# An attention kernel's TensorE program: the loops over pairs of heads written out, and the causal weighted sum of a key tile issued as one piece

### What does this kernel compute?

```python
# first attention: causal
logits = jnp.einsum('bhqd,bhkd->bhqk', q, k) * scale
logits = jnp.where(causal_mask, neg, logits)
attn = _softmax(logits, axis=-1)
out = jnp.einsum('bhqk,bhkd->bhqd', attn, v)
...
# second attention: not causal
score = jnp.einsum('bhqd,bhkd->bhqk', q, k) / np.sqrt(HEAD_DIM).astype(np.float32)
weights = jax.nn.softmax(score, axis=-1)
context = jnp.einsum('bhqk,bhkd->bhqd', weights, v)
```

### Which lines change?

Two things in TensorE's program, and nothing on the other engines. First, the loop over seven rounds is gone: all 32 pairs of each attention are written out in a row. With that the two pieces of a pair's last weighted sum move: the first still follows the first slot of the next pair, the second now follows its second slot. Second, in the causal attention `weigh` does the whole width of a key tile in one piece, between the two slots, and nothing after the second slot. So a causal key tile has at most four matmuls of up to 512 columns in place of up to eight of up to 256.

```diff
@@ -1136,6 +1136,8 @@
 
                 def weigh(p, u, kt, half):
 
+                    if at.causal and half:
+                        return
                     if half == 0:
                         pe.wait_ge(at.exp_done.handle, at.exp_done.at(p, sum(map(len, at.steps[:kt + 1]))))
                         if kt == 0:
@@ -1143,7 +1145,7 @@
                             pe.wait_ge(at.ctx_evac.handle, at.ctx_evac.at(p, 0))
                     n, j0 = at.width[kt]
                     for par in range(2):
-                        lo, hi = max(j0[par], 2 * half), 2 * half + 2
+                        lo, hi = (j0[par], 4) if at.causal else (2 * half, 2 * half + 2)
                         if lo >= hi:
                             continue
                         stop = kt + 1 == TB or at.width[kt + 1][1][par] >= hi
@@ -1153,7 +1155,7 @@
                             last = pe.matmul(pv[32 * k:32 * k + 32, lo * P:hi * P], Vop[u][:, kt, a, :],
                                              by_head(Pr[kt % 4])[:, a, c:c + (hi - lo) * P], start=kt == 0 and half == 0,
                                              stop=stop, tile_position=(0, 32 * k), skip_group_check=True)
-                    if half:
+                    if at.causal or half:
                         last.then_inc(at.pv_done.handle, 1)
 
                 def side_by_side(p, u, kt, a, ahead, last_pair=False):
@@ -1163,29 +1165,34 @@
                         if ahead is not None:
                             maxima(*ahead, kt, a, half)
 
-                def pair(it, u, ahead, ahead_next, last):
-
-                    p = it * RING + u
-                    later = lambda n: (it + (u + n) // RING, (u + n) % RING)
-                    second = later(2) if ahead else None
-                    third = later(3) if ahead_next else None
+                def pair(p):
+
+                    u = p % RING
+                    ahead = (p + 2) // RING, (p + 2) % RING
+                    if p + 2 >= PAIRS:
+                        ahead = None
+                    last = p == PAIRS - 1
                     for kt in range(TB):
                         if kt:
-                            side_by_side(p, u, kt, 0, second, last)
+                            side_by_side(p, u, kt, 0, ahead, last)
                             weigh(p, u, kt - 1, 0)
-                        side_by_side(p, u, kt, 1, second, last)
+                        elif p:
+                            weigh(p - 1, (u - 1) % RING, TB - 1, 0)
+                        side_by_side(p, u, kt, 1, ahead, last)
                         if kt:
                             weigh(p, u, kt - 1, 1)
+                        elif p:
+                            weigh(p - 1, (u - 1) % RING, TB - 1, 1)
                         if kt == TURN and not last:
                             turn_maxima(p + 1, (u + 1) % 2, at.exp_done.at(p, at.before[None] + 1))
-                    if third is not None:
-                        s = at.loaded[third[1]]
-                        pe.wait_ge(s.handle, s.at(third[0], 16 * LOADS))
+                    third = (p + 3) // RING, (p + 3) % RING
+                    if p + 3 < PAIRS:
+                        pe.wait_ge(at.loaded[third[1]].handle, at.loaded[third[1]].at(third[0], 16 * LOADS))
+                    else:
+                        third = None
                     if not last:
                         pe.wait_ge(at.mrow_ready.handle, at.mrow_ready.at(p + 1, 32))
                         side_by_side(p + 1, (u + 1) % RING, 0, 0, third)
-                    weigh(p, u, TB - 1, 0)
-                    weigh(p, u, TB - 1, 1)
 
                 for u in range(2):
                     s = at.loaded[u]
@@ -1200,11 +1207,10 @@
                 pe.wait_ge(at.loaded[2].handle, at.loaded[2].at(0, 16 * LOADS))
                 pe.wait_ge(at.mrow_ready.handle, at.mrow_ready.at(0, 32))
                 side_by_side(0, 0, 0, 0, (0, 2))
-                with pe.Fori(0, PAIRS // RING - 1) as it:
-                    for u in range(RING):
-                        pair(it, u, True, True, False)
-                for u in range(RING):
-                    pair(PAIRS // RING - 1, u, u < 2, u < 1, u == RING - 1)
+                for p in range(PAIRS):
+                    pair(p)
+                weigh(PAIRS - 1, RING - 1, TB - 1, 0)
+                weigh(PAIRS - 1, RING - 1, TB - 1, 1)
 
 
             with pe.Fori(0, ROUNDS) as it:
```

### Where does the old version spend its time?

How to read it: one execution, slowest core, us unless ns; L and a number is a source line. 1 busy time by engine, 2 the same in 40 slices (tenths; PEclk the granted TensorE clock), 3 DMA queues, 4 the chain that set the end, 5 groups by cost and what they waited for, 6 DMA issues and landing times.

```text
span 1915.8 us, 43755 instructions
## 1 busy us (share of the span) xinstructions
PE 1555.1 (81%) x14368; PEld 640.0 (33%) x14376; DVE 1344.5 (70%) x1884; ACT 1162.8 (61%) x2355; POOL 170.5 (9%) x416
## 2 busy tenths in 40 slices
PE   3588988898999489747975699999999999975655
PEld 2344444444444244334432122222222222213332
DVE  3656767676674344664456798999989989907776
ACT  4346767676676232243223398898988989973444
POOL 4300000000010000020001000000000000000000
PEclk9669989899897679977996699999999999997878
DMA  4421111111110300032003111111101101021000
GB/s 109 144 46 35 33 33 32 35 30 34 28 39 11 92 1 1 1 47 54 0 0 45 23 30 25 29 27 24 32 25 30 26 24 32 15 51 45 10 12 22
DMA packets 104540, 63.63 MB, mean 33 GB/s; under 512 B 69600, under 2 KB 85168, under 8 KB 104336
## 3 DMA queue, kind: packets, MB, share of 16 engines
q1 hardware_dynamic: 100976, 57.46, 12.6%
q0 software_dynamic: 1616, 1.89, 0.4%
q10 hardware_dynamic: 1744, 1.45, 0.3%
HBM read 40.03 MB, written 19.92 MB: 31 GB/s over the span
## 4 chain that ended last, share of the span: by engine, by line
PE 62%; DVE 13%; SPq 9%; issue 7%; ACT 5%; DMA 3%; ACTq 1%; DVEq 0%; POOL 0%; POOLq 0%
PE bank L1153 21%; PE bank L1131 18%; PE bank L1280 3%; PE wide L1266 3%; SPq L443 3%; PE bank L1266 3%; SPq L404 3%; DVE negm L898 3%; PE wide L1099 2%; ACT Pr L677 2%; SPq L402 2%; DVE st L815 2%; DVE qk L881 2%; PE wide L1046 2%; DMA Qop<-mst 1%
## 5 line engine op out<-in xcount | busy, mean ns | idle before, releaser
L898 DVE TENSOR_REDUCE negm<-wide 128x1 f32<-128x1024 f32 (+3 forms) x896 | 952.7, 1104 | 201.5 <-PE wide L1080 145.6
L677 ACT ACTIVATE Pr<-bank 128x512 f32<-128x512 f32 (+3 forms) x1792 | 883.3, 552 | 219.3 <-PE bank L1080 106.4
L1131 PE MATMUL bank<-Qop,Kop 51*128 51x512 bf16 (+3 forms) x1984 | 572.7, 357 | 71.8 <-issue 44.1
L1099 PE MATMUL wide<-Kop,Qop 48*128 48x512 bf16 (+3 forms) x1792 | 553.9, 386 | 49.1 <-DVE negm L898 40.9
L1153 PE MATMUL bank<-Pr,Vop 128*32 128x256 f32 (+1 forms) x6912 | 563.5, 390 | 6.7 <-ACT Pr L677 4.5
L1131 PEld LDWEIGHTS bank<-Qop,Kop 51*128 51x128 bf16 x1984 | 146.6, 95 | 426.2 <-ACT Pr L677 312.1
L1153 PEld LDWEIGHTS bank<-Pr,Vop 128*32 128x32 f32 x6912 | 146.5, 110 | 245.5 <-issue 129.2
L1099 PEld LDWEIGHTS wide<-Kop,Qop 48*128 48x128 bf16 x1792 | 126.6, 95 | 106.3 <-DVE negm L898 80.9
L1046 PE MATMUL wide<-ident,xn 128*128 128x128 f32 x128 | 30.3, 422 | 107.7 <-DVE xn L833 107.7
L1080 PE MATMUL bank<-masks,identb 64*128 64x128 bf16 (+1 forms) x512 | 105.6, 214 | 0.0
L1080 PE MATMUL wide<-masks,identb 64*128 64x128 bf16 (+1 forms) x512 | 105.2, 214 | 0.0
(11 more groups left out here) (212 smaller groups left out, 1590.8 us busy)
## 6 DMA issues: line engine op xcount, KB each, us to landing
ctxT<-cst SPq DMA_DIRECT2D x256, 18.0 KB
scr_0q<-parts SPq DMA_DIRECT2D x4, 768.0 KB, 4.0
scr_0k<-parts SPq DMA_DIRECT2D x4, 768.0 KB, 5.3
Qop<-scr_0q SPq DMA_DIRECT2D x64, 48.0 KB
Kop<-scr_0k SPq DMA_DIRECT2D x64, 48.0 KB
scr_1q<-parts SPq DMA_DIRECT2D x64, 48.0 KB, 2.3
scr_1k<-parts SPq DMA_DIRECT2D x64, 48.0 KB, 2.3
Qop<-scr_1q SPq DMA_DIRECT2D x64, 48.0 KB
```

The costliest lines, as they stand in the source:

```text
L677: act.activation(by_head(Pr[kt % 4])[:, a, c:c + n], at.bank[e][:, 0:n], ACT.Exp)\
L898: dve.tensor_reduce(negm[u % 2][:, heads[0]:heads[-1] + 1, qt], src, AX.X, ALU.max, negate=True)\
L1099: last = pe.matmul(w[:, 0:m], Qop[u][rows, tok(qt)], Kop[u][rows, c:c + m], start=True, stop=not diag)
L1131: last = pe.matmul(at.bank[e][:, c:c + n[par]], Kop[u][rows, tok(kt)], q, start=True, stop=not diag)
```

### How fast was the old version?

| what | value |
|---|---|
| time before, median of 3 runs | 1913.63 us (1911.79 to 1918.27) |
| the profiled execution: time, span | 1917.38 us, 1915.8 us |
| mean granted TensorE clock | 0.874 of full |
| busy share of the span: PE, DVE, ACT | 81%, 70%, 61% |
| exponentials (L677, ACT) | 1792, 552 ns each in the mean |
| reductions of the maxima (L898, DVE) | 896, 1104 ns each in the mean |
| weighted sums (L1153, PE) | 6912 matmul records, 563.5 us busy |
| scores (L1131, PE) | 1984 records, 572.7 us busy |
| causal attention: first to last copy of a pair's sums | 137.6 to 639.6 us of the span |
| other attention: the last copy | 1712.4 us of the span |

### What was predicted before the run?

TensorE sets the pace around its jumps and in causal attention; elsewhere VectorE and ScalarE are as full. 1913.6 - 52 + 16 + 8 = 1886 us, 8 times in 10 between 1862 and 1908.

### Did it help?

Change in run time: +1.9%.

| | before | changed |
|---|---|---|
| median | 1915.95 us (1911.79 to 1918.41) | 1952.37 us (1940.37 to 1963.74) |
| ratio, 95% interval | | 1.019 (1.012 to 1.027) |
| profiled execution: span | 1915.8 us | 1962.2 us |

The kernel became slower by 1.9%; 1886 us had been forecast. The profiled execution of the changed kernel is the slowest of its four (1963.7 us; the others took 1960.0, 1944.8 and 1940.4 us), so totals are taken from the medians and only the sizes inside the kernel from its trace.

A forecast was written before the change was run, and what follows sets the result against it.

The forecast's parts named there:

- 52 us saved at the jumps: Both attentions: removing TensorE's twelve backward loop jumps, 31 and 21 us over their neighbours, saves 52 us, all on the path.
- 16 us lost in the causal attention: Causal attention: one-piece sum nets 1 us lost a pair, about half absorbed by a DMA wait; 0.5 us x 32.
- 8 us lost by the moved piece: Non-causal attention: ScalarE's context copy waits some 0.5 us longer; 0.2 to 0.3 us reaches the 18.57 us period.
- VectorE's own jump leaves no gap, so I expect nothing of ScalarE's: Loop jumps: no stall expected from ScalarE's own jump, since VectorE's shows no gap; no time counted for it.
- the forecast of 31 us there: Non-causal attention: six pairs across a jump, 24.51 us against 18.57, together exceed their neighbours by 31 us.
- 21 us forecast: Causal attention: six pairs across a jump, 19.46 us against 15.14, together exceed their neighbours by 21 us.
- the second slot's scores come late and ScalarE starves: Causal attention: scores behind the whole sum cost ScalarE 0.2 us in each of eight key tiles, against 0.56 saved.
- the wait for the DMA of the maxima rows: End of a causal pair: this existing wait absorbs about half of the 1 us net loss a pair.
- The strongest way to the other side: Causal attention: starving loses 0.3 us net in each of eight key tiles, none absorbed: 77 us, total 1947; slower given 0.09.

### Why was the prediction wrong?

**The main cause.** The change made the kernel slower by 1.9% (1915.95 to 1952.37 us) because, with TensorE's loop written out, the second piece of each non-causal pair's last weighted sum was moved behind the next pair's second slot. With that piece back in its old place, and all else as changed, the kernel took 1911.2 us, the same as the kernel before (ratio 1.002, interval 0.999 to 1.005): 41.1 us less, or 34 us by the two ratios, which is the whole loss within the noise. The other two parts, forecast to save 36 us together, nearly cancel: TensorE's loop written out alone gave 1878.7 us, 35.3 us less than the 1914.0 us beside it, and putting the causal sum into one piece between the slots took 32.5 us of that back (1911.2 us).

**Where the forecast of 1886 us failed.** It had the right three terms with the right signs: 52 us saved at the jumps, 16 us lost in the causal attention, 8 us lost by the moved piece. Taken in the order above they measured 35.3, 32.5 and 41.1 us, so all three erred to the same side. The largest error, 33 us, is the moved piece.

- *The moved piece, 8 us forecast, 41 us measured.* The mechanism was in part the forecast one: the piece stands behind a score that waits for ScalarE to free a PSUM bank (TensorE idle 0.97 us), and ScalarE's copy waits 0.75 to 0.86 us for the piece. The forecast let 0.2 to 0.3 us of this reach the period. With both loops written out, the move alone lengthened a pair from 18.50 to 19.18 us, by 0.68 us. What was missed altogether is the end. In the last two pairs TensorE has no maxima left to compute. With the moved piece its granted clock fell there from 1.00 to 0.50, the 1.2 GHz level, after an idle time of 0.89 us, and the two pairs took 32.2 and 30.2 us in place of 18.5 and 18.4. That is 25.5 us in one profiled execution. In the kernel with both loops written out the moved piece did the same again: the last two took 32.4 and 30.2 us, and the time went from 1849.2 to 1901.0 us. So the move cost about as much where no jump was left.
- *The jumps, 52 us forecast, 35 us measured.* The step that failed was "VectorE's own jump leaves no gap, so I expect nothing of ScalarE's". ScalarE jumps at the same place as TensorE, so its stall was hidden behind TensorE's. With TensorE's loop gone, ScalarE stood idle for 2.05 us after the copy in the non-causal attention, and a pair across the jump still took 21.9 us on average (23.7 before). With ScalarE's loop written out as well, these pairs took 18.50 us and the kernel 1849.2 us. So the reading of the profile before, idle "for nothing" on TensorE, was true and still not the whole: two engines were stalled side by side. By the profiled executions the forecast of 31 us there became 12.5 us. In the causal attention it erred the other way: 21 us forecast, 30.3 us measured.
- *The one-piece sum, 16 us forecast, 32.5 us measured.* That the second slot's scores come late and ScalarE starves was right: in a causal pair its waits between blocks were 0.50 to 0.90 us in place of 0.20 to 0.56 (apart from one of 1.24 at the end of a pair, where TensorE had itself waited). It was also right that the wait for the DMA of the maxima rows would take up a part: the kernel before has 14 such waits of TensorE, 15.1 us together, and the changed one has none. What the forecast mis-sized is the loss before that. TensorE itself now waits for ScalarE's weights ahead of the sum, 131 times and 51.9 us in the causal attention, a wait that the kernel before doesn't show there. With TensorE written out, causal pairs took 14.90 us with two pieces and 15.93 us with one, 1 us a pair where 0.5 had been forecast. It is the place that costs, not the width: with the one piece issued behind the second slot pairs took 15.02 us and the kernel 1877.7 us, the same as with two pieces.
- *Two terms that are not independent.* In the causal attention the forecast added "jumps gone" to "one piece". With one piece alone, and TensorE's loop still there, the jumps already cost nothing (15.99 us across one, 15.91 us otherwise), so writing out had nothing left to save there. So the sizes depend on the order: one piece alone cost 15.7 us (1929.7 us), and writing TensorE's loop out on top of it saved 18.5 us (1911.2 us). Together the two parts save 2.8 us in either order; 36 us had been forecast. That the 15.7 us look like the 16 us of the forecast is luck. In the profiled execution the causal attention grew by 3.9 us only, and the attention that is not causal, whose code is the same, by 10.7 us, at its jumps. The instruction queue moved 56 packets of 16 KB less with one piece. The Trainium skill's page "Runtime: NRT & Kernel Launch", section "Instruction fetch mechanics", says that a taken branch whose target isn't in the engine's window of loaded instructions forces a fetch before execution goes on; the trace agrees, with idle times of 2.9 to 3.5 us at the causal jumps of the kernel before and no such gap where the 56 packets are gone.

The strongest way to the other side that the forecast named, starving at full price, gave 1947 us and so came within 6 us of the 1952 us measured. That is luck too: it took the causal sum to cost 77 us, and it cost 32.5; the moved piece, which cost 33 us more than it was given there, and the jumps, which saved 17 us less, made up for the difference.

**What stays open.** What tips the clock in the last two pairs isn't isolated, and why the causal pairs without a jump became shorter when TensorE's loop was written out isn't either. In the attention that is not causal, TensorE's idle time at the place is 0.89 us with the moved piece and 0.67 us without, and it was busy 3.01 of 4.00 us against 3.23. Both profiled kernels with the moved piece fell, and all six without it held 1.00. But the length of the idle time alone doesn't decide it. In the causal attention TensorE is idle for 0.65 us at the same place: the kernel before fell to 0.50 there and took 20.2 and 19.9 us for its last two pairs, and the kernel with both loops written out, with the same 0.65 us, held 1.00 and took 13.7 and 12.9 us. Whether every timed execution fell can't be read. The four times of the changed kernel lie in two groups, 1940.4 and 1944.8 us and 1960.0 and 1963.7 us, which leaves room for some that fell later or not at all. So the 25.5 us of the last two pairs are what one profiled execution of the changed kernel lost, and not a share of the median.

### What carries over to other kernels?

Before a stall at a loop's jump is booked as a gain, ask which other engines jump at the same point: their stalls are hidden in the one that is seen, and show when it goes. When work is moved behind something that waits, follow who waits for the moved work, here a copy that frees the only accumulator bank, and price it at full size if that engine is as full as the others. And look at the stretches in which the kernel runs thin (the last items of a pipeline): here the clock fell there in both attentions, and with both loops written out the moved piece cost the last two pairs more than the 29 before them together (25.8 us against 19.6 us).

### What did the hardware show beyond what was expected?

- A jump's price goes with the length of the loop's body in this kernel. By the built program a round of ScalarE's loop has some 245 instructions in the causal attention and shows no gap, and some 310 in the other, where it stood idle for 2.05 to 2.3 us. A round of TensorE's (a matmul and its weight load counted as two, in float32 as four) has some 1820 with the causal sum in two pieces and stood idle for 2.9 to 3.5 us, some 1600 with one piece and no gap, and some 1760 in the other attention, where it stood idle for 2.9 us in the mean. No run changed the length of a body and nothing else. The Trainium skill's page "Advanced Engine Details and Errata", section "Control Flow Timing", gives a compare-and-branch some 108 ns; the gaps here are 19 to 32 times that where the body is long.
- TensorE stayed at 1.2 GHz for over 50 us in the last two pairs of the changed kernel. In the 14 stretches of 4 us between 1700 and 1756 us the profile shows it busy for 4.00 us in 13 and for 3.33 us in one. In the other kernel whose clock fell there (both loops written out, last piece moved), a slot with its piece of the sum took 1.97 us at that clock; where the clock held, it took 1.11 us. ScalarE then waited 0.89 us for every two blocks: TensorE, not ScalarE, set the pace. The Trainium skill's page "TensorE: Matmul & The Clock Gate", Part 1, says that "activity releases the throttle"; being busy by the profile's rows didn't release it here, so the measurement decides: the busy share in a profile is no proof that the clock comes back. In the causal attention of the kernel with TensorE alone written out, it did come back for a while, with TensorE busy for the same 4.00 of every 4.00 us.
